# Projection and its norm: tile-wise y, resident x, multiply on Pool, normalising on ScalarE

### What does this kernel compute?

```python
# x: [4, 4096, 1024], 16 heads of 64
q, k, v = split(x @ W_attn + b_attn)
w = softmax(causal(q @ k.T * scale / temperature + slope_h * (k_pos - q_pos)))
y = (w @ v).reshape(B, T, C)
x = layernorm(x + y @ W_proj + b_proj)          # the stage that is changed
h = silu(x @ w1.T * w1_s) * (x @ w2.T * w2_s)   # 4096 wide
h = gelu(h @ h1.T * h1_s)
h = gelu(h @ h2.T * h2_s)
x = layernorm(x + h @ w3.T * w3_s)
```

### What was edited?

The scratch tensor of y is laid out tile by tile, so that a tile is loaded in one transfer of 4 KB pieces, and attention stores each 64-row block in pieces of 512 B where they had 2 KB. Own x is loaded whole into a resident tile xz during attention, and Pool adds the bias there. VectorE adds the projection to it in place, one tile ahead. Pool issues the loads of the reciprocals and does the multiply into y_n. The normalised tile is written by ScalarE, once as bf16 for the transposes and once in place as f32, by scale and bias; VectorE computes the bias -mean * rstd in one more small operation. ScalarE evicts the transposed tile t - 1 ahead of normalising tile t. The last of the four sets of reciprocals is taken at tile 2.

```diff
--- before.py
+++ after.py
@@ -164,7 +164,7 @@
     W_proj = inp("W_proj", [C, C])
     b_proj = inp("b_proj", [C])
     M_scr = scratch("M_scr", [H, NT], BF16)
-    y_scr = scratch("y_scr", [8, 2, 64, NT], F32)
+    y_scr = scratch("y_scr", [16, 128, 8, 128], F32)
     sum_scr = scratch("sum_scr", [4, 2, 8, 512], F32)
     rec_scr = scratch("rec_scr", [4, 2, 8, 512], F32)
     x2_scr = scratch("x2_scr", [NT, C], F32)
@@ -221,12 +221,10 @@
     ytile = [sb(Cs, f"ytile{i}", [128, 8, 128], F32) for i in range(3)]
     rtile = [sb(Cs, f"rtile{i}", [128, 8, 128], F32) for i in range(3)]
     y_n = [sb(Cs, f"y_n{i}", [128, 8, 128], BF16) for i in range(3)]
-    xo_t = [sb(Cs, f"xo_t{i}", [128, C], F32) for i in range(3)]
-    zbuf = [sb(Cs, f"zbuf{i}", [128, C], F32) for i in range(2)]
+    xz = sb(Cs, "xz", [128, 16, C], F32)
     bnst = sb(Cs, "bnst", [128, 12], F32)
     mvar = sb(Cs, "mvar", [128, 3], F32)
-    rstd = sb(Cs, "rstd", [128, 4], F32)
-    x2t = [sb(Cs, f"x2t{i}", [128, C], F32) for i in range(2)]
+    rstd = sb(Cs, "rstd", [128, 5], F32)
     x2bf = [sb(Cs, f"x2bf{i}", [128, C], BF16) for i in range(2)]
     fm_stage = [sb(Cs, f"fm_stage{i}", [128, 8, 128], BF16) for i in range(2)]
     Cs.close()
@@ -291,8 +289,9 @@
     rec_ok = sem("rec_ok")
     rec_st = sem("rec_st")
     yt_in = [sem(f"yt_in{i}") for i in range(3)]
-    xt_in = [sem(f"xt_in{i}") for i in range(3)]
+    xt_in = sem("xt_in")
     yn_ok = sem("yn_ok")
+    rt_in = [sem(f"rt_in{i}") for i in range(3)]
     xb_ok = sem("xb_ok")
     pj_mm = sem("pj_mm")
     z_ok = sem("z_ok")
@@ -304,7 +303,7 @@
     x2bf_ok = sem("x2bf_ok")
     tr_mm = sem("tr_mm")
     fm_ok = sem("fm_ok")
-    x2_st = [sem(f"x2_st{i}") for i in range(2)]
+    x2_st = sem("x2_st")
     fm_st = [sem(f"fm_st{i}") for i in range(2)]
     x2fm_in = sem("x2fm_in")
     w12_in = [sem(f"w12_in{i}") for i in range(2)]
@@ -657,12 +656,14 @@
         for t in range(16):
             e.wait_ge(mv_ok, 3 * t + 3)
             e.activation(rstd[:, 0:1], mvar[:, 2:3], ACT.Sqrt).then_inc(root_ok, 1)
-            e.wait_ge(x2_ok, t + 1)
-            if t >= 2:
-                e.wait_ge(tr_mm, t - 1)
-            e.copy(x2bf[t % 2][:], x2t[t % 2][:]).then_inc(x2bf_ok, 1)
             if t >= 1:
                 feature_major(t - 1)
+            e.wait_ge(rs_ok, 4 * t + 4)
+            e.activation(x2bf[t % 2][:], xz[:, t, :], ACT.Identity, bias=rstd[:, 4:5],
+                         scale=rstd[:, 3:4]).then_inc(x2bf_ok, 1)
+            e.wait_ge(x2bf_ok, t + 1)
+            e.activation(xz[:, t, :], xz[:, t, :], ACT.Identity, bias=rstd[:, 4:5],
+                         scale=rstd[:, 3:4]).then_inc(x2_ok, 1)
         feature_major(15)
         end_of_stage(e, 1)
 
@@ -796,24 +797,15 @@
             elif what == "y" and at[0] == H - 1 and at[1] > 0:
                 reciprocals(at[1] - 1)
 
-        def normalised(tt):
-            e.wait_ge(yt_in[tt % 3], 64 * (tt // 3 + 1))
-            if tt >= 3:
-                e.wait_ge(pj_mm, tt - 2)
-            e.tensor_tensor(y_n[tt % 3][:], ytile[tt % 3][:], rtile[tt % 3][:],
-                            ALU.mult).then_inc(yn_ok, 1)
-
-        normalised(0)
-        normalised(1)
-        reciprocals(3)
-        for t in range(16):
-            z = zbuf[t % 2]
+        def residual(t):
             e.wait_ge(pj_mm, t + 1)
             e.wait_ge(xb_ok, t + 1)
-            if t >= 2:
-                e.wait_ge(x2_ok, t - 1)
-            e.tensor_tensor(z[:], bank(2 * (t % 3), n=1024), xo_t[t % 3][:],
+            e.tensor_tensor(xz[:, t, :], bank(2 * (t % 3), n=1024), xz[:, t, :],
                             ALU.add).then_inc(z_ok, 1)
+
+        residual(0)
+        for t in range(16):
+            z = xz[:, t, :]
             e.wait_ge(z_ok, t + 1)
             e.bn_stats(bnst[:, 0:6], z[:, 0:512]).then_inc(st_ok, 1)
             e.bn_stats(bnst[:, 6:12], z[:, 512:1024]).then_inc(st_ok, 1)
@@ -823,23 +815,24 @@
             e.tensor_scalar_add(mvar[:, 1:2], mvar[:, 1:2], 1e-5).then_inc(mv_ok, 1)
             e.wait_ge(mv_ok, 3 * t + 2)
             e.reciprocal(mvar[:, 2:3], mvar[:, 1:2]).then_inc(mv_ok, 1)
-            if t + 2 < 16:
-                normalised(t + 2)
+            if t + 1 < 16:
+                residual(t + 1)
+            if t == 2:
+                reciprocals(3)
             e.wait_ge(root_ok, t + 1)
             e.scalar_tensor_tensor(rstd[:, 1:2], rstd[:, 0:1], rstd[:, 0:1], mvar[:, 1:2],
                                    ALU.mult, ALU.mult).then_inc(rs_ok, 1)
-            e.wait_ge(rs_ok, 3 * t + 1)
+            e.wait_ge(rs_ok, 4 * t + 1)
             e.tensor_scalar(rstd[:, 2:3], rstd[:, 1:2], -0.5, 1.5, ALU.mult,
                             ALU.add).then_inc(rs_ok, 1)
-            e.wait_ge(rs_ok, 3 * t + 2)
+            e.wait_ge(rs_ok, 4 * t + 2)
+            if t >= 1:
+                e.wait_ge(x2_ok, t)
             e.tensor_tensor(rstd[:, 3:4], rstd[:, 0:1], rstd[:, 2:3], ALU.mult).then_inc(rs_ok, 1)
-            e.wait_ge(rs_ok, 3 * t + 3)
-            if t >= 2:
-                e.wait_ge(x2bf_ok, t - 1)
-                e.wait_ge(x2_st[t % 2], 16 * (t // 2))
-            e.tensor_scalar(x2t[t % 2][:], z[:], mvar[:, 0:1], rstd[:, 3:4], ALU.subtract,
-                            ALU.mult).then_inc(x2_ok, 1)
-            e.wait_ge(x2_ok, t + 1)
+            e.wait_ge(rs_ok, 4 * t + 3)
+            e.scalar_tensor_tensor(rstd[:, 4:5], mvar[:, 0:1], -1.0, rstd[:, 3:4], ALU.mult,
+                                   ALU.mult).then_inc(rs_ok, 1)
+            e.wait_ge(rs_ok, 4 * t + 4)
         end_of_stage(e, 1)
 
         for p in range(2):
@@ -1029,20 +1022,32 @@
             e.wait_ge(q_st[i], 32 * 4)
         e.dma_start(out=Wp_sb[:], in_=W_proj.rearrange("(g p) m -> p g m", p=128)).then_inc(wp_in, 16)
         e.dma_start(out=bproj_bc[:], in_=b_proj[None, :].broadcast_to([128, C])).then_inc(wp_in, 16)
-        for tt in range(2):
-            e.dma_start(out=xo_t[tt][:],
-                        in_=x_own[128 * tt:128 * tt + 128, :]).then_inc(xt_in[tt], 16)
+        e.dma_start(out=xz[:], in_=x_own.rearrange("(t p) m -> p t m", p=128)).then_inc(xt_in, 16)
         e.wait_ge(wp_in, 32)
+        e.wait_ge(xt_in, 16)
         for tt in range(16):
-            if tt + 2 < 16:
-                if tt >= 1:
-                    e.wait_ge(z_ok, tt)
-                e.dma_start(out=xo_t[(tt + 2) % 3][:],
-                            in_=x_own[128 * tt + 256:128 * tt + 384, :]
-                            ).then_inc(xt_in[(tt + 2) % 3], 16)
-            e.wait_ge(xt_in[tt % 3], 16 * (tt // 3 + 1))
-            e.tensor_tensor(xo_t[tt % 3][:], xo_t[tt % 3][:], bproj_bc[:],
-                            ALU.add).then_inc(xb_ok, 1)
+            e.tensor_tensor(xz[:, tt, :], xz[:, tt, :], bproj_bc[:], ALU.add).then_inc(xb_ok, 1)
+
+        def load_reciprocals(tt):
+            J, cols = tt // 4, slice(128 * (tt % 4), 128 * (tt % 4) + 128)
+            e.wait_ge(rec_st, 16 * (J + 1))
+            for s in range(2):
+                e.dma_start(out=rtile[tt % 3][64 * s:64 * s + 64, :, :],
+                            in_=rec_scr[None, J, s, :, cols].broadcast_to([64, 8, 128])
+                            ).then_inc(rt_in[tt % 3], 16)
+
+        for tt in range(3):
+            load_reciprocals(tt)
+        for tt in range(16):
+            e.wait_ge(yt_in[tt % 3], 16 * (tt // 3 + 1))
+            e.wait_ge(rt_in[tt % 3], 32 * (tt // 3 + 1))
+            if tt >= 3:
+                e.wait_ge(pj_mm, tt - 2)
+            e.tensor_tensor(y_n[tt % 3][:], ytile[tt % 3][:], rtile[tt % 3][:],
+                            ALU.mult).then_inc(yn_ok, 1)
+            if tt + 3 < 16:
+                e.wait_ge(yn_ok, tt + 1)
+                load_reciprocals(tt + 3)
         end_of_stage(e, 1)
 
         def load_w12(p, i):
@@ -1150,17 +1155,9 @@
             e.dma_start(out=Qh[slot][64:68, :], in_=qinit[:]).then_inc(head_in[slot], 16)
 
         def load_tile(tt):
-            J, cols = tt // 4, slice(128 * (tt % 4), 128 * (tt % 4) + 128)
             if tt >= 3:
                 e.wait_ge(yn_ok, tt - 2)
-            for s in range(2):
-                rows = slice(64 * s, 64 * s + 64)
-                e.dma_start(out=ytile[tt % 3][rows, :, :],
-                            in_=y_scr[:, s, :, 128 * tt:128 * tt + 128].rearrange("g d t -> d g t")
-                            ).then_inc(yt_in[tt % 3], 16)
-                e.dma_start(out=rtile[tt % 3][rows, :, :],
-                            in_=rec_scr[None, J, s, :, cols].broadcast_to([64, 8, 128])
-                            ).then_inc(yt_in[tt % 3], 16)
+            e.dma_start(out=ytile[tt % 3][:], in_=y_scr[tt]).then_inc(yt_in[tt % 3], 16)
 
         def store_reciprocals(J):
             e.wait_ge(rec_ok, J + 1)
@@ -1194,8 +1191,11 @@
                 h, J = at
                 g = 4 * h + J
                 e.wait_ge(y_ev, g + 1)
```

(11 more changed lines are left out.)

### What did one profiled run look like?

One profiled execution on the slowest core, in us unless ns is written; L12 is line 12 of the kernel. 1 busy time (PEld: TensorE's weight loads), 2 busy tenths in 40 slices (PEclk: granted clock), 3 DMA queues, 4 the chain that ended last, 5 costly groups with the idle time before them and its releaser, 6 DMA issues.

```text
span 3698.8 us, 47687 instructions; the slowest of 8 cores (3677.1 to 3698.8 us)
## 1 busy us (share of the span) xinstructions
PE 3404.4 (92%) x16016; PEld 1551.7 (42%) x16016; DVE 1609.6 (44%) x2350; ACT 1046.3 (28%) x1416; POOL 245.0 (7%) x410
## 2 busy tenths in 40 slices
PE   3999999999998556999999899999999999899997
PEld 1443444444444222444444344444444444344443
DVE  1305777777775362333333433323233333533314
ACT  0042666776677321111111111102111111111101
POOL 0000000000000130000000000000100000000000
PEclk8999999999999877999999999999999999999999
DMA  9272321221110875545544444574544444444563
GB/s 164 81 150 66 76 39 27 42 41 31 35 26 14 164 205 108 91 68 93 91 82 86 78 82 89 91 156 95 97 75 83 88 86 83 82 82 84 92 131 86
DMA packets 207132, 318.34 MB, mean 86 GB/s; under 512 B 96019, under 2 KB 141204, under 8 KB 203444
## 3 DMA queue, kind: packets, MB, share of 16 engines
q0 software_dynamic: 56880, 210.56, 32.3%
q1 hardware_dynamic: 150020, 104.73, 12.2%
HBM read 465.77 MB, written 50.79 MB: 140 GB/s over the span
## 4 chain that ended last, share of the span: by engine, by line
PE 84%; DVE 6%; DMA 5%; issue 3%; ACT 1%; SPq 1%; DVEq 0%; ACTq 0%; POOLq 0%
PE ps L490 40%; PE ps L519 12%; PE ps L431 7%; PE ps L414 7%; PE ps L572 6%; PE ps L448 5%; PE ps L386 4%; PE ps L368 2%; DVE Mparts L789 1%; DMA x_scr<-x2t 1%; ACT PT L640 1%; DMA V_scr<-Vstag 1%; DVE masked L783 1%; DMA id_bf<-ident 1%; SPq L1161 1%
## 5 line engine op out<-in xcount | busy, mean ns | idle before, releaser
L490 PE MATMUL ps<-Tm,Rw 128*128 128x512 bf16 x3072 | 687.3, 380 | 7.2 <-DVE Rw L881 7.2
L640 ACT ACTIVATE PT<-ps 128x1024 bf16<-128x1024 f32 (+1 forms) x720 | 574.3, 816 | 246.7 <-PE ps L431 211.0
L789 DVE TENSOR_REDUCE Mparts<-ps 128x1 f32<-128x1024 f32 x384 | 457.5, 1221 | 115.6 <-PE ps L414 113.4
L519 PE MATMUL ps<-Tm,Rw 128*128 128x512 bf16 x2048 | 446.1, 381 | 25.7 <-DMA Tm<-x2fm_scr 22.1
L490 PE MATMUL ps<-bbuf,Rw 128*128 128x512 bf16 x2048 | 457.3, 382 | 12.4 <-DVE tmps L926 12.4
L490 PEld LDWEIGHTS ps<-Tm,Rw 128*128 128x128 bf16 x3072 | 301.4, 98 | 372.6 <-issue 12.7
L490 PE MATMUL ps<-abuf,Rw 128*128 128x512 bf16 x2048 | 453.1, 379 | 1.0 <-DVE tmps L926 1.0
L431 PE MATMUL ps<-Qh,Kh 84*128 84x512 bf16 (+3 forms) x1344 | 374.7, 346 | 32.2 <-ACT PT L640 24.9
L414 PE MATMUL ps<-Kh,Qh 84*128 84x512 bf16 (+1 forms) x1152 | 341.8, 374 | 46.4 <-DVE Mparts L783 23.6
L448 PE MATMUL ps<-PT,Vh 128*65 128x512 bf16 (+3 forms) x1344 | 354.1, 347 | 0.9 <-ACT PT L640 0.7
L519 PEld LDWEIGHTS ps<-Tm,Rw 128*128 128x128 bf16 x2048 | 200.5, 98 | 270.9 <-issue 32.9
(11 more groups left out here) (102 smaller groups left out, 2115.8 us busy)
## 6 DMA issues: line engine op xcount, KB each, us to landing
Rw<-h1q POOLq DMA_DIRECT2D x128, 512.0 KB, 7.4
Rw<-h2q POOLq DMA_DIRECT2D x128, 512.0 KB, 7.7
Rw<-w12q POOLq DMA_DIRECT2D x64, 512.0 KB, 5.2
Rw<-w3q POOLq DMA_DIRECT2D x32, 512.0 KB, 6.1
V_scr<-Vstag SPq DMA_DIRECT2D x64, 130.0 KB, 1.8
Vh<-V_scr SPq DMA_DIRECT2D x16, 520.0 KB
x_fm<-xq POOLq DMA_DIRECT2D x8, 1024.0 KB, 46.4
K_scr<-Kstag SPq DMA_DIRECT2D x16, 512.0 KB, 5.8
```

The lines of the kernel that those rows point to most:

```text
L490: mm = e.matmul(bank(dst), Rw[:, w, k, :], rhs(k), start=(fresh and k == 0), stop=(k == 15), skip_group_check=not fresh)
L519: mm = e.matmul(bank(4 * (i % 2) + 2 * w + ts), Rw[:, slot, 8 * w + c, :], T4[:, 8 * ts + c, :], start=(c == 0), stop=(c == 7))
L640: e.activation(PT[ci % NPT][:, 0:w], psum[0:128, r0:r0 + w], ACT.Exp).then_inc(pt_ok, 1)
L789: e.reduce_max(Mparts[:, qt, part:part + 1], bank(b0, n=w), axis=AX.X).then_inc(p1_red, 1)
```

### How fast was the old version?

| | |
|---|---|
| time, median of 3 | 3715.94 us (3704.3 to 3801.66) |
| time of the profiled execution | 3700.31 us |
| span of its slowest core | 3698.8 us (cores 3677.1 to 3698.8) |
| PE, DVE, ACT, POOL busy | 92%, 44%, 28%, 7% |
| last attention eviction (chain of waits) | 1226.61 us |
| first load of the next stage (chain of waits) | 1405.37 us, landing takes 16.00 us |

### Did it help?

The edit saved 1.5% of the run time.

The changed kernel takes 3649.02 us (median) against 3712.41 us before: ratio 0.9845, 95% interval 0.9815 to 0.9875, or 57 us of 3712 (46 to 69).

A forecast was written before the change was run, and what follows sets the result against it. The prediction took transfers to bound the projection stage: 155 us of transfer time falling to about 124, 115 of it the stage's, at a 0.9 share 128 us. Sum: 3712 - 50 + 3 = 3665 us, range 3632 to 3700.

The forecast's parts named there:

- The transfers are the limit, not TensorE: Projection stage, 178 us for 16 tiles: transfer engines busy 0.75 to 0.90 of the time, TensorE 9 to 15 of 30 us.
- Own x leaves the stage, 26 us: Projection stage, software queue: 13 loads of 512 KB of x_own go, perhaps 26 us of transfer time.
- y in 4 KB instead of 512 B pieces, 5 us: Projection stage, transfers of y: larger pieces should save about 5 us of transfer time.
- The other bytes keep their time: Projection stage: the rest of the transfers, 62.9% or 126 us of the 200 us window, keeps its bytes.
- the 9 us taken off for the next stage's first load: Of about 124 us transfer time left, 9 belong to the next stage's first load, leaving 115 us for the projection stage.
- At the 0.9 share seen, 128 us: Projection stage: 115 us of transfer time at a busy share of 0.9 gives a 128 us stage, 50 less.
- The engines fit under that: Projection stage, per tile: VectorE under 5 us, ScalarE about 3.4, Pool near 4, so engines stay below the transfers.
- Attention pays 3 us: Attention: 16 bias additions and x_own's load hide behind TensorE; 3 us allowed for these and the finer y stores.
- The way to a slower kernel: an issue of reciprocals costs Pool 5 us: Projection stage, Pool's software queue: 12.4 us a tile, stage 198 us, kernel 3735 us; slower by over 2% had chance 0.04.
- Its 104 us for a stage over 2% faster: Projection stage: a gain over 2% would need about 104 us, below the transfer time estimated; chance 0.15.

### Why was the prediction nearly right in size, and which steps missed?

The prediction said 3665 us, 47 us less than a kernel of 3712; measured were 3649 us and, by the ratio of 0.9845, 57 us less (46 to 69). The size came out nearly right with a part of luck: transfer time was put 8 us too high and the share in which it would fit too high as well, and the two errors work against each other. The main cause is that the projection stage, which spans 178.9 us on the median core and now spans 125.1, has fewer and larger transfers to wait for: y in 4 KB pieces and own x loaded in attention took 30 of the 54 us, and 33 us of the transfer engines' busy time (142 to 110). The second cause is that x2 is written in place, so that VectorE waits for no store: 17 us of the stage, 15 us of them time in which the transfer engines had been idle. Moving the multiply to Pool and the normalising to ScalarE took 7 us. (The stage runs from attention's last copy to the next stage's first load, median of the eight cores; transfer time is the busy share of the transfer engines times its length, mean of the cores, and idle time the rest.)

- **"The transfers are the limit, not TensorE."** Right for the larger part. With the changed kernel loading 6.8 MB of own x a second time, into memory that nobody reads, the stage grew by 23 us (125.1 to 147.8). In the changed kernel the transfer engines were busy 1.00 and 1.03 of the two stretches from 1260 to 1320 us. But before the change they sat idle 36 of 178 us, and the gain holds 19 us of that.
- **Own x leaves the stage, 26 us.** Right in size: alone it took 26 us from the stage, 25 us from transfer time and 24 us from the kernel.
- **y in 4 KB instead of 512 B pieces, 5 us.** Undersized: alone it took 11 us from the stage and 12 us from the kernel. The prediction gave no working for its 5 us. On the software queue own x in pieces of 4 KB took 210 ns of a transfer engine a piece (queue time x 16 over the number of pieces in its bytes, 1240 to 1340 us, mean of 16 traces of cores, 181 to 244). Fitting the hardware queue's time to its numbers of pieces of up to 256 B, of 512 B and of 4 KB, over 60 traces of cores in eight kernels, gives 44 ns for one of 512 B and 274 ns for one of 4 KB, most of those being stores. By these a tile of y is 1024 x 44 / 16 = 2.8 us in small pieces and 128 x 210 to 274 / 16 = 1.7 to 2.2 us in large ones, an estimate of 10 to 18 us over 16 tiles; transfer time fell by 11. The Trainium skill (DMA: Bandwidth & Descriptors, Specifications) gives 512 B as the least size for line rate. Here 512 B in 44 ns are 11.6 GB/s of an engine and 4 KB in 210 ns are 19.5 GB/s; the measurement decides, and 512 B pieces are not at the full rate in this stage.
- **The other bytes keep their time.** Right as far as the runs show. The reciprocals went to Pool's queue, where 512 B took 55 ns (mean of 16 traces of cores, 44 to 68) against the fitted 44 ns on SyncE's; at that price 13 tiles would be 13 x 1024 x 11 / 16 = 9 us more of transfer time, an estimate. Two kernels that differ in this queue and its semaphores, both with the arithmetic on VectorE, show none of it: stages of 132.3 and 132.5 us, transfer time 109 us with Pool's queue and 108 with SyncE's. The sum of transfer time was still too high: the prediction had 155 - 9 = 146 us before and 115 after, measured were 142 and 107. About 4 us of that lie in the 9 us taken off for the next stage's first load, where the 20 us behind the stage (1405 to 1425 us) hold 14 us of transfer time (0.68 busy), and 6 us in y.
- **"At the 0.9 share seen, 128 us."** This is the step that failed, hidden by its result. Before, the transfer engines were busy 0.80 of the whole stage (142 of 178 us), not 0.9; the share of 0.90 is that of the stretch from 1260 to 1290 us. The prediction's own 146 us in 178 are 0.82, at which its 115 us would be a stage of 140 us and a kernel of 3677. The changed kernel reaches 107 us in 124, a share of 0.86, only since other waits went. With y tile by tile, own x resident and all else as before, the slowest core's share was 0.75 in the stretch from 1240 to 1340 us, VectorE waited 42.5 us for the stores of x2, and these two parts, worth 11 and 26 us alone, made 30 us together. Written in place, x2 needs no such wait, and the stage fell by another 16.5 us, its idle transfer time from 39 to 25 us. The prediction named the wait (39.5 us in the profile before) and that it would go, but gave it no time of its own.
- **"The engines fit under that", so that work taken from VectorE is worth nothing.** Nearly: it made their relief worth nothing, and it is worth 7 us. With multiply and normalising write back on VectorE in the changed kernel (34 us of its work) the stage took 132.3 us, not 125.1. The 2.42 us that the profile before shows for the multiply was not its own: with no arithmetic on Pool beside it, it takes 1.23 us on VectorE. The Trainium skill (GPSIMD Engine Reference, Specifications) says that Pool shares its SBUF interfaces with VectorE and contends with VectorE's instructions of two SBUF inputs. The traces agree: 2420 ns with Pool's additions in the same stage, 1225 ns without, and each multiply that met an addition ended just behind it (lines at the end).
- **Attention pays 3 us** for the load, the additions and the finer stores. It paid nothing: attention ends at 1221.3 us before and 1221.4 us after. The load of own x runs from 379 us and Pool adds for 37 us from 424 us, while VectorE's reductions, which read one operand from PSUM, keep their 1221 ns. Rows of the changed kernel, 420 to 465 us:

```profile
L1029 POOL TENSOR_TENSOR xz<-xz,bproj_bc 128x1024 f32<-128x1024 f32 x16 | 37.0, 2352 | 44.1 <-DMA xz<-x_own 44.1
L790 DVE TENSOR_REDUCE Mparts<-ps 128x1 f32<-128x1024 f32 x23 | 27.4, 1221 | 6.9 <-PE ps L413 6.8
```

- **The way to a slower kernel: an issue of reciprocals costs Pool 5 us.** It costs 0.70 us (22 issues, 15.2 us), below the 0.90 us of the issue with 1024 rows that the prediction argued from.

The terms as predicted were 26 + 5 us of transfer time, a share of 0.9, and 3 us given back. (Its 104 us for a stage over 2% faster leave out those 3 us; with them it is 101.) As measured in the stage they are 30 us for the two transfer parts, 16.5 us for the buffer, 7 us for the engines, and nothing given back. What stays open: why the cores of one kernel differ by up to 18 us in this stage after the change (113 to 131 us); what SyncE's queue for the reciprocals would cost with Pool at the multiply; and the 3 us between the 54 us of the stage's medians and the 57 us of the ratio, which is inside its interval (the mean core span fell by 54).

### What carries over to other kernels?

In a stage limited by transfers, divide busy transfer time from idle time over the whole stage, not over its best stretch: the busy part shrinks with bytes and larger pieces, the idle part only by taking away the waits that hold transfers up (here a buffer that must be stored before it is written again). A wait that a change removes is a term of the sum with its own number. Take an engine's time for an operation from a place where its neighbour is as busy as it will be after the change.

### What did the runs show of the hardware that was not expected?

- A load broken into 512 B pieces costs more than its bytes: 5.24 MB of reciprocals took 43.2 us of the software queue's time in 100 us on the slowest core (36.2 on the mean of the cores), where 4.61 MB of own x in 4 KB pieces had taken 16.2 us (15.7).
- VectorE's f32 multiply of 128 x 1024 with both inputs in SBUF took 1225 ns alone and 2420 ns on average in the stage where Pool was adding f32 tiles; Pool's own additions and multiplies took 2350 ns in both kernels. It was not slowed but held: on three cores of the kernel before (0, 2 and 5) 38 multiplies met an addition already running, and each ended 1.1 us after the end of that addition, or of the run of up to three additions. The longest took 6.93 us. One pair of the kernel before (start us, length us): the addition ends at 1254.13 us, the multiply at 1255.23.

```profile
1251.78 2.35 POOL L1044 TENSOR_TENSOR xo_t<-xo_t,bproj_bc 128x1024 f32<-128x1024 f32 x1
1253.11 2.12 DVE L803 TENSOR_TENSOR y_n<-ytile,rtile 128x1024 bf16<-128x1024 f32 x1 [0.35 <-DMA rtile<-rec_scr]
```

- The same issue varied 27-fold: that of one y tile's load in 4 KB pieces took SyncE 0.32 to 8.5 us, with a median of 4.4, on the slowest core of the changed kernel. No run shows why.
